# Expert gates moved from the expert tiles to the read-back of a graph layer with eight experts

**Trace summary.** The page is one execution under the profiler, slowest core; times in us unless marked ns, Lnnn a source line. Parts: engine busy times, 40 slices in busy tenths (PEclk is TensorE's granted clock), DMA queues, the critical chain, the costliest instruction groups (busy, mean ns, idle before and its releaser), DMA issues.

```text
span 619.7 us, 13620 instructions
## 1 busy us (share of the span) xinstructions
PE 545.6 (88%) x5035; PEld 502.7 (81%) x5035; DVE 492.9 (80%) x1130; ACT 366.0 (59%) x660; POOL 136.8 (22%) x133
## 2 busy tenths in 40 slices
PE   2999969999999999998899999999887779999930
PEld 1487759999999998888799999999776769999930
DVE  4888979999999997889869924565866888888784
ACT  3257967777877777025144312454668568999810
POOL 2000000000000000000000000166736377775560
PEclk9899979999999999999899999999987999999985
DMA  5999999977866600002351666636367255556886
GB/s 158 233 283 283 283 282 362 357 248 252 325 234 208 284 2 18 2 1 98 169 197 69 265 266 266 264 92 194 87 199 251 77 145 169 184 162 177 238 214 224
DMA packets 80505, 121.17 MB, mean 196 GB/s; under 512 B 8920, under 2 KB 69117, under 8 KB 78776
## 3 DMA queue, kind: packets, MB, share of 16 engines
q1 hardware_dynamic: 70968, 107.03, 55.6%
q0 software_dynamic: 9472, 13.27, 6.9%
HBM read 50.00 MB, written 72.21 MB: 197 GB/s over the span
## 4 chain that ended last, share of the span: by engine, by line
PE 55%; DVE 20%; ACT 7%; DMA 7%; issue 6%; POOL 2%; SPq 1%; DVEq 1%; ACTq 0%; POOLq 0%
PE psB L1712 21%; PE psC L1597 5%; DVE hot L918 4%; PE psA L1610 4%; PE psB L1937 3%; PE psD L1610 3%; ACT counts L2030 3%; PE psC L1712 3%; DMA xs<-expert_slots 2%; DMA expert_slots<-rows,place 2%; POOL expert_slots L717 2%; PE psD L1778 2%; PE psC L1968 2%; PE psD L1968 1%; PE psA L1921 1%
## 5 line engine op out<-in xcount | busy, mean ns | idle before, releaser
L1712 PE MATMUL psB<-hs,counts 125*128 125x256 f16 x1600 | 214.2, 276 | 5.4 <-DVE sum_both L1093 3.0
L1712 PEld LDWEIGHTS psB<-hs,counts 125*128 125x128 f16 x1600 | 173.8, 140 | 8.8 <-ACT counts L2030 3.4
L918 DVE TENSOR_TENSOR hot<-iota_j,places 128x2048 bf16<-128x2048 bf16 x128 | 155.3, 1222 | 12.2 <-PE psA L1610 6.0
L717 POOL DMA_INDIRECT expert_slots<-rows,place x50 | 63.2, 1265 | 71.8 <-issue 55.6
L706 POOL IOTA row_of<- 128x25 f32 x1 | 0.2, 237 | 353.0 <-DVE acc L984 353.0
L2030 ACT CAST counts<-psD 128x1000 f16<-128x1000 f32 x64 | 63.6, 994 | 14.7 <-PE psD L1610 14.7
L2030 ACT CAST counts<-psA 128x1000 f16<-128x1000 f32 x64 | 63.3, 989 | 13.1 <-PE psA L1610 12.3
L1937 PE MATMUL psB<-xT_hi,w_now 128*128 128x256 f32 x256 | 49.0, 294 | 6.0 <-issue 5.0
L1610 PE MATMUL psA<-hot 128*128 128x125 bf16 x512 | 49.9, 222 | 4.5 <-DVE hot L918 3.0
L1712 PE MATMUL psC<-hs,counts 125*128 125x256 f16 x400 | 53.4, 274 | 0.0
L1610 PE MATMUL psD<-hot 128*128 128x125 bf16 x512 | 49.8, 221 | 2.6 <-DVE hot L918 2.6
(11 more groups left out here) (354 smaller groups left out, 1046.7 us busy)
## 6 DMA issues: line engine op xcount, KB each, us to landing
expert_slots<-zeros SPq DMA_DIRECT2D x16, 1768.0 KB, 17.7
kept_counts<-counts SPq DMA_DIRECT2D x6, 4000.0 KB, 12.5
counts<-kept_counts SPq DMA_DIRECT2D x6, 4000.0 KB, 12.9
xs<-expert_slots SPq DMA_DIRECT2D x32, 272.0 KB, 3.1
back<-expert_out SPq DMA_DIRECT2D x10, 560.0 KB
out_dram<-acc SPq DMA_DIRECT2D x5, 560.0 KB
acc<-in_x_dram SPq DMA_DIRECT2D x2, 1120.0 KB
w_raw<-in_L_ffn_w_dram SPq DMA_DIRECT2D x1, 2048.0 KB, 12.4
```

What stands on the lines that cost most here:

```text
L717: pool.indirect_dma_start(slots[:, :], bass.IndirectOffsetOnAxis(place[0:PT, j, n:n + 1], 0), rows[0:PT, c, d, :], None).then_inc(spread[s ...
L918: v.tensor_tensor(hot[:, slot].rearrange("p g w n s -> p (g w) n s"), iota_j[:, :, :].unsqueeze(1).to_broadcast([P, 2 * pairs, P, PAIR]), ...
L1712: m = pe.matmul(sum_bank(g, d), counts5[0:PT, buf, a, d, :], hs2[0:PT, a, :, :].rearrange("p q f -> p (q f)"), start=first, stop=last, ski ...
```

**Timings so far.**

| what | before |
|---|---|
| median of 3 runs | 624.23 us |
| profiled execution, its own time | 621.59 us |
| its span in the trace | 619.7 us |
| PE busy | 545.6 us (88%) |
| DVE busy | 492.9 us (80%) |
| ACT busy | 366.0 us (59%) |
| POOL busy | 136.8 us (22%) |
| PE busy in 540 to 560 us, of 20 | 20.00 us |
| DVE busy in 480 to 500 us, of 20 | 16.18 us |
| DVE busy in 590 to 600 us, of 10 | 8.70 us |
| scatter of token rows (L717), 50 of them | 1188 ns each, median; 3.7 / 4.2 / 9.0 us to landing (min / median / max) |

**Computes.**

```python
logits = tokens.astype(jnp.float32) @ router_w.astype(jnp.float32).T
probs = jax.nn.softmax(logits, axis=-1)
rw, re = jax.lax.top_k(probs, TOP_K)                       # TOP_K = 2
rw = rw / jnp.maximum(rw.sum(-1, keepdims=True), 1e-12)
combine = jnp.zeros((N, E), tokens.dtype).at[jnp.arange(N)[:, None], re].set(rw)
out = tokens
for e in range(E):
    h = jax.nn.gelu(tokens @ w1[e] + b1[e], approximate=False)
    y = h @ w2[e] + b2[e]
    out = out + combine[:, e:e + 1] * y
```

**Patch.** The gate leaves the expert tile: the two multiplications of each tile by its gates and the copy of the gate columns go, and POOL scatters after the addition of b2. The row shrinks from 272 to 264 words. When a result is read back, DVE multiplies it by the gate and adds it in one operation for each of the five nodes of a partition, where one plain addition did a whole 125x1280 half before. The gap of all blocks is kept, one tanh (at tile 6) and two operations on DVE (at tile 8) give all gates, and nine written table loads of ScalarE (four for Tanh, five for Sqrt) go.

```diff
-ROW = DIM + 2 * EXPERTS
+ROW = DIM + EXPERTS
-ZERO_RUN = 136
+ZERO_RUN = 132
...
             def spread_block(c):
-                pool.wait_ge(weights_in_row, 2 * c + 2)
+                pool.wait_ge(weights_in_row, c + 1)
...
-                    pool.wait_ge(y_ok, 2 * t + q + 1)
+                    pool.wait_ge(b2_added, 2 * t + q + 1)
                     pool.indirect_dma_start(expert_out[:, :], ...
...
                 v.tensor_tensor(member[0:PT], pick[0:PT, 0], pick[0:PT, 1], ALU.add).then_inc(member_ok, 1)
-                v.wait_ge(prob_tanh, c + 1)
+                v.scalar_tensor_tensor(rows[0:PT, c, :, DIM:ROW], pick[0:PT, 1], float(NODES),
+                                       row_of[0:PT, W * c:W * c + W].unsqueeze(2).to_broadcast([PT, W, EXPERTS]), ALU.mult, ALU.add).then_inc(weights_in_row, 1)
+                v.tensor_tensor(gap[0:PT, c], top[0:PT, :, 1], top[0:PT, :, 0], ALU.subtract).then_inc(logit_ok, 1)
+
+            def shares():
+
+                v.wait_ge(prob_tanh, 1)
                 for j in range(2):
                     st.did(v.tensor_scalar(share[0:PT, j], half_gap[0:PT], 0.5 - j, 0.5, ALU.mult, ALU.add))
-                st.wait()
-                st.did(v.tensor_tensor(picked[0:PT], pick[0:PT], share[0:PT].unsqueeze(3).to_broadcast([PT, 2, W, EXPERTS]), ALU.mult))
...
-                v.tensor_tensor(rows[0:PT, c, :, DIM:DIM + EXPERTS], picked[0:PT, 0], picked[0:PT, 1], ALU.add).then_inc(weights_in_row, 1)
...
-                if j:
-                    st.wait()
-                    v.tensor_tensor(a, a, back[0:PT, c % BACK_BUFS, 1], ALU.add).then_inc(out_ready, 1)
-                else:
-                    st.did(v.tensor_tensor(a, a, back[0:PT, c % BACK_BUFS, 0], ALU.add))
+                st.wait()
+                for d in range(W):
+                    part = slice(DIM * d, DIM * d + DIM)
+                    added = v.scalar_tensor_tensor(a[:, part], back[0:PT, c % BACK_BUFS, j, part], share[0:PT, j, c, d:d + 1], a[:, part], ALU.mult, ALU.add)
+                    if j:
+                        added.then_inc(out_ready, 1)
+                    else:
+                        st.did(added)
...
-                    v.tensor_copy(gate[:, t % 2, :], xs[:, t % X_BUFS, :, bass.ds(DIM + e, 1)].rearrange("p q a -> p (q a)")).then_inc(gate_ok, 1)
...
-                    for q in range(2):
-                        v.wait_ge(b2_added, 2 * t + q + 1)
-                        v.tensor_scalar(y_of(t)[:, q, :], y_of(t)[:, q, :], gate[:, t % 2, q:q + 1], None, ALU.mult).then_inc(y_ok, 1)
...
+                if t == 8:
+                    shares()
...
-            def gap_tanh(c):
-
-                act.wait_ge(logit_ok, c + 1)
+            def gap_tanh():
+
+                act.wait_ge(logit_ok, C)
...
-            act.preload_act_table(ACT.Tanh)
-            gap_tanh(0)
             agg_copy(1)
-            act.preload_act_table(ACT.Sqrt)
             agg_copy(2)
...
-                if t == 2:
-                    gap_tanh(4)
+                if t == 6:
+                    gap_tanh()
```

More of the change, by code:

```diff
@@ L325, in gps_layer @@
             topi = sb("topi", [P, W, 8], mybir.dt.uint32, st)
-            gap = sb("gap", [P, W], F32, st)
-            half_gap = sb("half_gap", [P, W], F32, st)
+            gap = sb("gap", [P, C, W], F32, st)
+            half_gap = sb("half_gap", [P, C, W], F32, st)
             shift = sb("shift", [P, W], F32, st)
-            share = sb("share", [P, 2, W], F32, st)
+            share = sb("share", [P, 2, C, W], F32, st)
             pick = sb("pick", [P, 2, W, EXPERTS], F32, st)
@@ L360, in gps_layer @@
             bias_now = sb("bias_now", [P, 2, 2], F32, st)
-            gate = sb("gate", [P, 2, 2], F32, st)
             to_row = sb("to_row", [P, Y_BUFS, 2], I32, st)
@@ L471, in gps_layer @@
         gate_row_ok = sem("gate_row_ok")
-        gate_ok = sem("gate_ok")
         upped = sem("upped")
         down = sem("down")
-        y_ok = sem("y_ok")
         returned = [sem(f"returned{b}") for b in range(Y_BUFS)]
@@ L637, in read_back @@
                 if c >= BACK_BUFS:
-                    sp.wait_ge(out_ready, c - BACK_BUFS + 1)
+                    sp.wait_ge(out_ready, W * (c - BACK_BUFS + 1))
                 for b in range(Y_BUFS):
@@ L654, in _ @@
                     sp.wait_ge(slots_transposed, n - X_BUFS + 1)
-                    sp.wait_ge(gate_ok, n - X_BUFS + 1)
                     sp.wait_ge(gate_row_ok, n - X_BUFS + 1)
@@ L665, in store @@
             def store(c):
-                sp.wait_ge(out_ready, c + 1)
+                sp.wait_ge(out_ready, W * (c + 1))
                 for lo, hi in ((0, 112), (112, PT)):
@@ L1163, in router @@
                     st.did(v.max_index(topi[0:PT, d, :], top[0:PT, d, :], logit[0:PT, d, :]))
-                v.tensor_tensor(gap[0:PT], top[0:PT, :, 1], top[0:PT, :, 0], ALU.subtract).then_inc(logit_ok, 1)
                 st.wait()
@@ L1170, in router @@
                 v.tensor_tensor(member[0:PT], pick[0:PT, 0], pick[0:PT, 1], ALU.add).then_inc(member_ok, 1)
-                v.wait_ge(prob_tanh, c + 1)
+                v.scalar_tensor_tensor(rows[0:PT, c, :, DIM:ROW], pick[0:PT, 1], float(NODES),
[3 more added lines that the diff above has]
+                v.wait_ge(prob_tanh, 1)
                 for j in range(2):
                     st.did(v.tensor_scalar(share[0:PT, j], half_gap[0:PT], 0.5 - j, 0.5, ALU.mult, ALU.add))
-                st.wait()
-                st.did(v.tensor_tensor(picked[0:PT], pick[0:PT], share[0:PT].unsqueeze(3).to_broadcast([PT, 2, W, EXPERTS]), ALU.mult))
-                v.scalar_tensor_tensor(rows[0:PT, c, :, DIM + EXPERTS:ROW], pick[0:PT, 1], float(NODES),
-                                       row_of[0:PT, W * c:W * c + W].unsqueeze(2).to_broadcast([PT, W, EXPERTS]), ALU.mult, ALU.add).then_inc(weights_in_row, 1)
-                st.wait()
-                v.tensor_tensor(rows[0:PT, c, :, DIM:DIM + EXPERTS], picked[0:PT, 0], picked[0:PT, 1], ALU.add).then_inc(weights_in_row, 1)
             def slot_places(c):
@@ L1474, in _ @@
                         v.wait_ge(returned[t % Y_BUFS], 32 * (t // Y_BUFS))
-                    v.tensor_scalar(to_row[:, t % Y_BUFS, :], xs[:, t % X_BUFS, :, bass.ds(e + (DIM + EXPERTS), 1)].rearrange("p q a -> p (q a)"), float(SKIP), None,
+                    v.tensor_scalar(to_row[:, t % Y_BUFS, :], xs[:, t % X_BUFS, :, bass.ds(e + DIM, 1)].rearrange("p q a -> p (q a)"), float(SKIP), None,
                                     ALU.add).then_inc(gate_row_ok, 1)
-                    v.tensor_copy(gate[:, t % 2, :], xs[:, t % X_BUFS, :, bass.ds(DIM + e, 1)].rearrange("p q a -> p (q a)")).then_inc(gate_ok, 1)
                 if 0 <= t + 1 < MOE_TILES:
@@ L1486, in _ @@
                 if t >= 0:
-                    v.wait_ge(gate_ok, t + 1)
                     if t == 0:
@@ L2216, in _ @@
             token_copies(1)
-            act.preload_act_table(ACT.Tanh)
-            gap_tanh(1)
-            act.preload_act_table(ACT.Sqrt)
             second_high(6, 1)
@@ L2225, in _ @@
             token_copies(2)
-            act.preload_act_table(ACT.Tanh)
-            gap_tanh(2)
             agg_copy(3)
             w1_high(0)
-            act.preload_act_table(ACT.Sqrt)
             w1_high(1)
@@ L2237, in _ @@
             second_high(7, 2)
-            act.preload_act_table(ACT.Tanh)
-            gap_tanh(3)
             agg_copy(4)
             w2_high(0)
-            act.preload_act_table(ACT.Sqrt)
             w2_high(1)
```

**Predicted.** PE bounds to about 435 us, then row scatters; DVE from 480 us, PE in tiles 12 to 27, DVE again from 585 us. Sum: -2.5 - 0.5 - 1.1 + 0.4 = -3.7 us, so 620.5 us, range 616.0 to 624.3.

**Outcome.** The kernel now needs 3.2% more time.

| what | before | after |
|---|---|---|
| median | 622.72 us (6 runs beside it) | 641.54 us (641.08 to 644.50, 6 runs) |
| ratio to before | | 1.0316, 95% interval 1.0291 to 1.0342 |
| profiled execution, its own time | 621.59 us | 641.63 us |
| its span in the trace | 619.7 us | 639.8 us |
| DVE busy | 492.9 us | 475.7 us |

A forecast was written before the change was run, and what follows sets the result against it.

The forecast's parts named there:

- the prediction's first sentence: Up to 464 us: no change, PE full to about 435 us, then row scatters and their landing set tile 0's start.
- The way named for a slower kernel: Last block's scatter: 1056-byte rows land in 9.0 us, not 4.2; 625.3 us, 626 with dearer additions; chance of slower 0.09.
- Start of the experts: Tile 0's start, set by the row scatters and their landing: no gain expected up to 464 us.
- Tiles 0 to 3: From 480 us to the last block's places, DVE bounds; dropped gate multiplications, router gate operations and gate copies save 2.3 us.
- First read-back: Near 579 us PE waits for a load behind this read-back; tile 21's results, half a microsecond earlier, shorten that.
- Last tiles: From 585 us DVE bounds: 0.6 us less in each of three tiles, two dearer additions between; net 1.1 us less.
- The additions: Read-back: five operations replace one, 0.4 us dearer each; those behind the last tile fill idle time, the very last costs 0.4.

**Why the prediction was wrong.**

The prediction was 620.5 us, 3.7 us faster, and the kernel took 641.54 us, 18.8 us slower. The main cause is the clearing of the expert rows in DRAM with zeros. Rows of 264 words made the clearing runs 528 bytes long in place of 544, one edge of each run then lies at an odd multiple of 16 bytes from the region's start, where all runs of before began and ended at multiples of 32, and the writes ran at 205 GB/s instead of 283. The first spill of counts, a write to DRAM that frees the buffer into which ACT casts the third chunk of the graph's counts, stands behind eleven clears in the same queue. It was issued at 111.25 us instead of 89.31, and ACT stood 23.8 us for that buffer, PE and DVE 23.3 and 24.2 us behind ACT. With runs of 1056 bytes and all else of the change kept, the kernel took 617.46 us; with runs of 528 bytes put alone into the kernel before, it took 647.76 us, against 622.11 for the kernel before beside both. The first shows that the runs are needed for the loss, the second that they suffice. That their place counts and not their length alone was shown by runs of 544 bytes begun 16 bytes later: 141 GB/s and 701.84 us.

**The step that failed** is the prediction's first sentence: up to 464 us it expected nothing, because PE is full to about 435 us and the table loads that go lie in idle time. It looked at that stretch for what the change does to ACT and DVE, and passed over the new run length, which acts there and nowhere else. A full PE was no protection, as there was hardly any slack: before, the spill was issued at 89.31 us and took 21.3 us to land, so it was there at 110.6 us, 2.5 us before ACT took the buffer at 113.14 us. After the change ACT stood ready for it from 111.0 us on (134.81 - 23.82), and the spill landed 23.5 us after its issue, at 134.8 us. So the 22 us by which it was issued later went through almost whole. The profile before had the warning: clears hold the queue ahead of the spill for 64 us, at full use of the DMA engines.

**The way named for a slower kernel** was narrower rows that land more slowly when scattered (a rise from 4.2 to 9.0 us for the last block, 626 us). The rows' new width was rightly suspected and the wrong transfer was charged with it. The last block's scatter landed in 3.96 us after and 4.22 before; it was the 26,880 rows' clearing that paid.

Two rules of the Trainium skill, page "DMA: Bandwidth & Descriptors", bear on this. Its section "Specifications" puts the least transfer for full rate at 512 bytes. All runs here are longer, and their rates go from 141 to 350 GB/s, so in this case the measurement differs. Its section "How a descriptor splits into AXI transactions" says that a transfer which does not begin on a 256-byte boundary also fetches, in beats of 32 bytes, what lies between the boundary below and its start. An estimate by that rule, for a region that begins on a boundary, gives 20.5 beats on average for a run of before and for a run of 528 bytes, and 21.5 for the run shifted by 16 bytes. By it a run of 528 bytes would take no longer than one of before and the shifted one 5% longer. By the measured rates on 16 engines they took 34% and 100% longer (30.8, 41.2 and 61.7 ns a run). The runs here are writes, and the measurement decides.

**The terms of the sum** can be judged in the changed kernel with 1056-byte runs, whose profiled span is 615.4 us against 619.7 before. Forecast -3.7 us, found -4.3 in the traces and -4.65 in the medians. The single terms were off more than their sum, so that the sum came near is in part luck. Each term is read from one trace of either kernel, and traces differ by about 1 us where rows and experts are the same: with only the clearing runs doubled in the kernel before, tile 0 is loaded at 462.65 us, 0.96 us later than in the kernel before itself. So terms of that size are not clear of the scatter.

- Start of the experts: forecast none; tile 0 is loaded 1.75 us earlier (459.94 instead of 461.69 us), 0.7 us of it from an earlier third scatter and 1.07 us from its landing, 7.31 us in place of 8.38. The narrower rows are not shown to be the reason: in the kernel before with its clearing runs doubled, whose rows are wide, this landing took 7.76 us.
- Tiles 0 to 3: forecast 2.3 us. The places of the last block are written 2.6 us earlier (495.01 instead of 497.60 us), of which the start brought 1.75; the lighter DVE brought about 0.85. DVE no longer bounds there throughout: it waits 0.75 us twice for PE. These are the windows of 480 to 500 and 500 to 520 us before, then of the kernel with the long runs (window, us, then busy us and instructions of PE, PEld, DVE, ACT, POOL, then the granted clock, DMA share, GB/s):

```profile
480.00:500.00 20.00, 15.10 (x125) 14.14 (x124) 16.18 (x80) 12.61 (x26) 8.06 (x9) 1.00 0.32 97
500.00:520.00 20.00, 16.66 (x140) 15.98 (x139) 16.42 (x61) 14.55 (x28) 16.03 (x14) 1.00 0.46 126
```

```profile
480.00:500.00 20.00, 17.77 (x140) 17.22 (x139) 14.48 (x70) 12.73 (x25) 10.17 (x11) 0.91 0.38 114
500.00:520.00 20.00, 17.16 (x131) 16.29 (x131) 13.83 (x45) 14.27 (x29) 16.04 (x14) 0.91 0.48 137
```

  DVE is lighter by 1.7 and 2.6 us, and PE, at 0.91 of full speed instead of 1.00, is the busier of the two. Twelve matmuls of L1963 for one tile take 2.94 us there in the chain of waits, against 1.43 at full clock. The granted clock was 0.51 in 492 to 494 us, the lower of the two levels (1.2 instead of 2.4 GHz); PE had been busy for 0.62 of 2 us in 488 to 490 us. Before, PE was busy for as little as 0.51 of 2 us in 490 to 492 us and the clock stayed at 1.00, so why it fell here is open.
- First read-back: forecast 2.5 + 0.5 us earlier, found 2.74 (566.64 instead of 569.38 us), of which the start brought 1.75.
- Last tiles: forecast 1.1 us (by its own figures, three times 0.6 less two times 0.4, it is 1.0); the last read-back is issued at 601.53 instead of 606.29 us, 4.76 us earlier, so this stretch gave 2.0 us.
- The additions: forecast 0.4 us dearer each, found 0.58 (2.07 against 1.49 us). Five in a row cost 0.41 us each, the upper end of the 0.35 to 0.41 that was assumed. Behind the last tile they run back to back. Timeline of DVE in the kernel with the long runs:

```profile
594.01 14.81 DVE L1447 SCALAR_TENSOR_TENSOR acc<-back,share,acc 125x256 f32<-125x256 f32 x35
609.18 2.07 DVE L1447 SCALAR_TENSOR_TENSOR acc<-back,share,acc 125x256 f32<-125x256 f32 x5 [0.35 <-DMA back<-expert_out]
```

  Before, DVE waited 2.8 and 1.6 us for the two halves of the last read-back; now it waits 0.35 us. The idle time that the prediction counted on is used up, and the end gave back about 0.5 us of the 4.76, where 0.4 was forecast.

How much of the 4.65 us belongs to the gates alone stays open: doubling the clearing runs in the kernel before, to 1088 bytes, gave 621.09 against 622.74 us, ratio 0.9975 (0.9944 to 1.0005), which neither shows nor excludes a share of the faster clears of up to 0.6%.

**What to carry to other kernels.**

When a change alters a row's width, list every transfer whose pieces are cut from that width, the clears too, and compare where their pieces begin and end as well as how long they are; here runs of 528 bytes in place of 1056 cost 3.9% (641.54 against 617.46 us). A transfer that nothing waits for can be the one to watch if it stands in the queue ahead of one that something does: read its distance, not only whether a wait shows. And a gain that is found behind a loss must be measured with the loss taken away, or it is missed: with the clears put right, the rest of the change was 4.65 us ahead (617.46 against 622.11 us, of which the faster clears may have a part), and the cut of a run of zeros hid it.

**What the runs showed of the hardware.**

Writing zeros from one SBUF tile to DRAM with all DMA engines busy, in 40 to 80 us, one trace each, where in place means begun and ended at multiples of 32 bytes from the region's start: 544-byte runs in place 283 GB/s; 528-byte runs end to end, one edge of each off by 16 bytes, 205 GB/s; 544-byte runs with both edges off, 141 GB/s; 1056-byte runs in place 340 GB/s, and 1088-byte runs 350 GB/s. Divided over 16 engines, a run takes 30.8 ns in place (544 bytes times 16 over 283 GB/s), 41.2 with one edge off and 61.7 with two. Runs of about twice the length in place take 49.7 ns (1056 bytes at 340 GB/s, 1088 at 350). A run of 528 bytes with both edges in place was not tried, nor starts and ends apart, so which edge costs what is open.

The plain transfers of the counts in the same queue, whose SBUF tiles the change moved by 16 bytes, are no slower for it: they reach 410 GB/s in 110 to 210 us both before and after.
